# A decoder layer on one core: group 0's cross-attention a step later, small operations moved, the last expert by batches

## The edit

Six edits. (1) Group 0's cross-attention starts at step 18 instead of 17, and its eight transposed scores stand in steps 23 to 26 instead of 22 to 26. (2) From step 33 on ScalarE copies the maxima (mx) right behind the gate's tanh, and VectorE does the outputs (ot) and the maxima's remainder (MR) between the gated product and HT instead of behind HT and PTs. (3) ScalarE's high weight parts (WH) stand at the end of a step instead of before the copy to VT. (4) The first query product of a group waits for the low tokens (XTl) only ahead of its third matmul. (5) HT and the down product of the last expert are done by batches, the second batch's product in bank 5. (6) Its sums, statistics, rstd and outputs follow by batches too.

```diff
@@ -52,9 +52,9 @@
 Q_STEP = lambda g: Y_STEP(g) + (0 if g == NG - 1 else 1)
-X_STEP = lambda g: Y_STEP(g) + (7 if g == NG - 1 else 6)
+X_STEP = lambda g: Y_STEP(g) + (7 if g in (0, NG - 1) else 6)
 SX_AT = (0, 0, 1, 2, 2, 3, 3, 4)
-ST_AT = lambda g: (5, 5, 6, 6, 7, 7, 8, 8) if g == NG - 1 else (5, 5, 6, 6, 7, 8, 9, 9)
+ST_AT = lambda g: (5, 5, 6, 6, 7, 7, 8, 8) if g in (0, NG - 1) else (5, 5, 6, 6, 7, 8, 9, 9)
 SX_STEP = lambda x: X_STEP(x // UG) + SX_AT[x % UG]
@@ -563,9 +563,11 @@
                     if END_STEP(grp) + 1 == n:
-                        pool.wait_ge(s["last_var"], grp + 1)
-                        gb = slice(GB * grp, GB * grp + GB)
-                        g.tensor_tensor(RS[:, gb], VE[:, gb], HALF[:, gb], ALU.pow).then_inc(s["last_rstd"], 1)
+                        width = 1 if grp == NG - 1 else GB
+                        for i in range(GB // width):
+                            pool.wait_ge(s["last_var"], grp + 1 + i)
+                            gb = slice(GB * grp + i, GB * grp + i + width)
+                            g.tensor_tensor(RS[:, gb], VE[:, gb], HALF[:, gb], ALU.pow).then_inc(s["last_rstd"], 1)
 
@@ -598,6 +600,14 @@
                              scale=float(DH) ** -0.5).then_inc(s["qs_done"], 1)
+
+            def maxima_high(n):
+                for kind, i in setup_items(n):
+                    if kind == "mx":
+                        act.wait_ge(s["mt_full"], i + 1)
+                        if i >= 2:
+                            act.wait_ge(m_in[i - 2], 16 * PARTS)
+                        a.activation(MXT[:, i % 2, 0, :], shared("mx", i)[0:H, 0:P], ACT.Copy).then_inc(s["mxh_done"], 1)
 
@@ -620,6 +630,8 @@
                                  ACT.Tanh, scale=0.5).then_inc(s["tanh_done"], 1)
+                if n >= F0:
+                    maxima_high(n)
                 f = n - F0 - 2
@@ -650,25 +662,14 @@
                         tokens_high(i)
-                for w in range(NW):
-                    if W_STEP(w) == n:
-                        act.wait_ge(raw_in[w // 4], 16)
-                        if w == 4:
-                            act.wait_ge(s["wvl_done"], 2)
-                        es = slice(2 * (w % 4), 2 * (w % 4) + 2)
-                        a.activation(WH[w // 4][:, es, :], RAW[w // 4][:, es, :], ACT.Copy).then_inc(s["wh_done"], 1)
                 for k in value_stage(n):
...
                                  ACT.Copy).then_inc(s["v_done"], 1)
-                for kind, i in setup_items(n):
-                    if kind == "mx":
-                        act.wait_ge(s["mt_full"], i + 1)
-                        if i >= 2:
-                            act.wait_ge(m_in[i - 2], 16 * PARTS)
-                        a.activation(MXT[:, i % 2, 0, :], shared("mx", i)[0:H, 0:P], ACT.Copy).then_inc(s["mxh_done"], 1)
+                if n < F0:
+                    maxima_high(n)
                 for m in range(NU):
@@ -697,6 +698,13 @@
                         a.activation(OT[:, b % 2, :], bank[PX_BANK][:, :], ACT.Copy).then_inc(s["px_read"], 1)
+                for w in range(NW):
+                    if W_STEP(w) == n:
+                        act.wait_ge(raw_in[w // 4], 16)
+                        if w == 4:
+                            act.wait_ge(s["wvl_done"], 2)
+                        es = slice(2 * (w % 4), 2 * (w % 4) + 2)
+                        a.activation(WH[w // 4][:, es, :], RAW[w // 4][:, es, :], ACT.Copy).then_inc(s["wh_done"], 1)
 
@@ -819,6 +827,21 @@
 
+            def small_items(n):
+                for kind, i in setup_items(n):
+                    if kind == "ot":
+                        heads = shared("ot", i)[:, :].rearrange("q (h c) -> q h c", h=H)
+                        dve.wait_ge(s["ot_full"], i + 1)
+                        link(v.reciprocal(XR[:, :], heads[:, :, XH]))
+                        v.tensor_tensor(NUM[:, :].rearrange("q (h d) -> q h d", h=H), heads[:, :, 0:XH],
+                                        XR[:, :, None].broadcast_to([P, H, XH]), ALU.mult).then_inc(s["num_done"], 1)
+                    elif kind == "mx":
+                        dve.wait_ge(s["mxh_done"], i + 1)
+                        if i:
+                            dve.wait_ge(s["mt_done"], i)
+                        v.tensor_tensor(MR[:, :], shared("mx", i)[0:H, 0:P], MXT[:, i % 2, 0, :],
+                                        ALU.subtract).then_inc(s["mxr_done"], 1)
+
             for n in range(STEPS):
@@ -863,33 +886,31 @@
                         tokens_low(i)
+                if n >= F0:
+                    small_items(n)
                 if 0 <= f < NF:
...
                         dve.wait_ge(s["dn_full"], f - 1)
-                    v.tensor_tensor(HT[:, f % 2, :, :].rearrange("i c t -> i (c t)"), u_bank(f)[:, :], gated,
-                                    ALU.mult).then_inc(s["hu_done"], 1)
+                    if f < LAST:
+                        v.tensor_tensor(HT[:, f % 2, :, :].rearrange("i c t -> i (c t)"), u_bank(f)[:, :], gated,
+                                        ALU.mult).then_inc(s["hu_done"], 1)
+                    else:
+                        for half in range(GB):
+                            c = slice(half * P, (half + 1) * P)
+                            v.tensor_tensor(HT[:, f % 2, :, c], u_bank(f)[:, :].rearrange("i (c t) -> i c t", c=2)[:, :, c],
+                                            SG[:, f % 2, :, c], ALU.mult).then_inc(s["hu_done"], 1)
                 k = n - PT_LAG
...
                     v.tensor_copy(PTs[:, k % 4, :], shared("pt", k)[:, :]).then_inc(s["pt_done"], 1)
+                if n < F0:
+                    small_items(n)
                 for kind, i in setup_items(n):
-                    if kind == "ot":
-                        heads = shared("ot", i)[:, :].rearrange("q (h c) -> q h c", h=H)
-                        dve.wait_ge(s["ot_full"], i + 1)
-                        link(v.reciprocal(XR[:, :], heads[:, :, XH]))
-                        v.tensor_tensor(NUM[:, :].rearrange("q (h d) -> q h d", h=H), heads[:, :, 0:XH],
-                                        XR[:, :, None].broadcast_to([P, H, XH]), ALU.mult).then_inc(s["num_done"], 1)
-                    elif kind == "mx":
-                        dve.wait_ge(s["mxh_done"], i + 1)
-                        if i:
-                            dve.wait_ge(s["mt_done"], i)
-                        v.tensor_tensor(MR[:, :], shared("mx", i)[0:H, 0:P], MXT[:, i % 2, 0, :],
-                                        ALU.subtract).then_inc(s["mxr_done"], 1)
-                    elif kind == "rt":
+                    if kind == "rt":
                         route(i, 0)
@@ -963,16 +984,17 @@
                     if END_STEP(grp) == n and grp == NG - 1:
-                        dve.wait_ge(s["dn_full"], NF)
-                        dve.wait_ge(s["y_acc"], LAST)
+                        last_bank = shared("dn", LAST), bank[PX_BANK]
                         for half, b in enumerate(bs):
-                            ins = v.scalar_tensor_tensor(Z[:, b, :], shared("dn", LAST)[:, half * D:(half + 1) * D],
-                                                         WT[:, grp, half, E - 1:E], Z[:, b, :], ALU.mult, ALU.add)
-                        link(ins)
-                        for b in bs:
-                            ins = v.bn_stats(BST[:, b, :], Z[:, b, :])
-                        mark(ins)
-                    if END_STEP(grp) + 1 == n:
+                            dve.wait_ge(s["dn_full"], NF + half)
+                            if half == 0:
+                                dve.wait_ge(s["y_acc"], LAST)
+                            link(v.scalar_tensor_tensor(Z[:, b, :], last_bank[half][:, half * D:(half + 1) * D],
+                                                        WT[:, grp, half, E - 1:E], Z[:, b, :], ALU.mult, ALU.add))
+                            link(v.bn_stats(BST[:, b, :], Z[:, b, :]))
+                            link(v.bn_aggr(BMV[:, b, :], BST[:, b, :]))
+                            v.tensor_scalar(VE[:, b:b + 1], BMV[:, b, 1:2], EPS, None, ALU.add).then_inc(s["last_var"], 1)
+                    if END_STEP(grp) + 1 == n and grp < NG - 1:
                         dve.wait_ge(s["dve_link"], chain[0])
@@ -980,8 +1002,8 @@
                     if END_STEP(grp) + 2 == n:
-                        dve.wait_ge(s["last_rstd"], grp + 1)
-                        for b in bs:
+                        for half, b in enumerate(bs):
+                            dve.wait_ge(s["last_rstd"], grp + 1 + (half if grp == NG - 1 else 0))
                             v.tensor_scalar(OUT[:, b, :], Z[:, b, :], BMV[:, b, 0:1], RS[:, b:b + 1], ALU.subtract,
@@ -1021,8 +1043,9 @@
                 to = room("t", t)
-                if not keys and u == 0:
-                    pe.wait_ge(s["xtl_done"], grp + 1)
+                first = not keys and u == 0
+                if first:
+                    pe.wait_ge(s["xth_done"], grp + 1)
```

(16 more changed lines are left out.)

## The computation

```python
x = _layernorm(x + self_attention(x, ln_gamma, ln_beta, Wq, Wk, Wv, Wo))  # 16 heads of 64, 4 groups of 256 tokens
x = _layernorm(x + cross_attention(ctx_2048, x, b, seq_len))              # 16 heads of 8, per batch, bias, key mask

def _L0_ffn_ref(hidden_states, router_w, gate_w, up_w, down_w):           # 8 experts of width 256, top 2
    probs = jax.nn.softmax(flat @ router_w.T)
    topk_prob, topk_idx = jax.lax.top_k(probs, 2)
    topk_prob = topk_prob / jnp.sum(topk_prob, axis=-1, keepdims=True)
    for e in range(E):
        w_e = jnp.sum(topk_prob * (topk_idx == e), axis=-1)
        g = jax.nn.silu(flat @ gate_w[e].T)
        u = flat @ up_w[e].T
        out = out + w_e[:, None] * (g * u @ down_w[e].T)
x = _layernorm(x + ffn(x))
```

## Where the time went without the edit

| | |
|---|---|
| median of 3 runs | 253.86 us |
| profiled execution | 250.98 us |
| its span | 249.2 us |
| TensorE (PE) busy | 226.4 us, 91% |
| VectorE (DVE) busy | 180.4 us, 72% |
| ScalarE (ACT) busy | 135.6 us, 54% |
| GpSimd (POOL) busy | 109.8 us, 44% |
| chain that ended last | PE 63%, DVE 14%, DMA 7%, issue 5%, ACT 5%, POOL 3% |
| mean granted TensorE clock | 0.998 |

### Its profile

How to read it: one execution, slowest core, us unless ns; L and a number is a source line. 1 busy time by engine, 2 the same in 40 slices (tenths; PEclk the granted TensorE clock), 3 DMA queues, 4 the chain that set the end, 5 groups by cost and what they waited for, 6 DMA issues and landing times.

```text
span 249.2 us, 6463 instructions
## 1 busy us (share of the span) xinstructions
PE 226.4 (91%) x2360; PEld 203.7 (82%) x2360; DVE 180.4 (72%) x471; ACT 135.6 (54%) x467; POOL 109.8 (44%) x159
## 2 busy tenths in 40 slices
PE   7789999999699889999878998999999899999991
PEld 7678888989589679888557887999798888999981
DVE  2498777798656974596984799855999468868863
ACT  3479467678535486773655433565453565444550
POOL 2386598547823756162453012541224322432432
PEclk9999999999999999999999999999999999999999
DMA  4995021367610015012034030330000000000000
GB/s 136 333 414 216 26 72 30 89 153 248 155 39 3 0 38 159 4 18 83 1 85 109 3 102 0 102 97 0 3 3 22 7 0 3 1 24 0 3 22 22
DMA packets 17704, 17.61 MB, mean 71 GB/s; under 512 B 3262, under 2 KB 16072, under 8 KB 16712
## 3 DMA queue, kind: packets, MB, share of 16 engines
q1 hardware_dynamic: 16808, 16.66, 22.5%
q10 hardware_dynamic: 864, 0.53, 0.7%
HBM read 11.69 MB, written 5.25 MB: 68 GB/s over the span
## 4 chain that ended last, share of the span: by engine, by line
PE 63%; DVE 14%; DMA 7%; issue 5%; ACT 5%; POOL 3%; SPq 1%; POOLq 0%; DVEq 0%; ACTq 0%
PE bank L1240 11%; PE bank L1005 10%; PE bank L1006 8%; PE bank L1007 8%; PE bank L1011 6%; PE bank L1049 5%; PE bank L1088 4%; PE bank L1075 3%; PE bank L1221 3%; ACT EX L641 3%; PE bank L1204 3%; DMA q_rows<-QT 2%; DMA QP<-q_rows 2%; DVE NMX L825 2%; PE bank L1130 2%
## 5 line engine op out<-in xcount | busy, mean ns | idle before, releaser
L641 ACT ACTIVATE EX<-bank,NMX 128x128 f32<-128x128 f32 x128 | 45.7, 368 | 39.0 <-DVE NMX L825 38.9
L512 POOL TENSOR_TENSOR EX<-EX,RCP 128x512 f32<-128x512 f32 x32 | 33.5, 1048 | 41.1 <-DVE RCP L927 40.8
L621 ACT ACTIVATE SG<-bank 128x512 f32<-128x512 f32 x32 | 19.1, 598 | 39.0 <-PE bank L1007 39.0
L1240 PE MATMUL bank<-WD,HT 128*128 128x128 f32 x256 | 35.1, 280 | 2.0 <-DVE MR L890 1.0
L1240 PEld LDWEIGHTS bank<-WD,HT 128*128 128x128 f32 x256 | 31.2, 191 | 3.6 <-DVE HT L871 2.5
L523 POOL TENSOR_TENSOR Z<-WY,Z 128x256 f32<-128x256 f32 x27 | 19.7, 729 | 32.6 <-ACT WY L634 32.6
L851 DVE SCALAR_TENSOR_TENSOR SG<-SG,bank 128x512 f32<-128x512 f32 x32 | 21.9, 684 | 16.5 <-ACT SG L621 16.4
L878 DVE COPY PTs<-bank 128x512 f32<-128x512 f32 x32 | 22.0, 689 | 13.0 <-PE bank L1011 12.9
L818 DVE TENSOR_REDUCE NMX<-bank 128x4 f32<-128x512 f32 x32 | 21.8, 682 | 9.8 <-PE bank L1130 9.8
L641 ACT ACTIVATION_READ_ACCUMULATOR EX<-bank,NMX 128x1 f32 x128 | 26.2, 205 | 0.0
L678 ACT ACTIVATE E<-bank 128x512 f32<-128x512 f32 x32 | 17.6, 594 | 12.9 <-PE bank L1204 12.9
(11 more groups left out here) (157 smaller groups left out, 594.7 us busy)
## 6 DMA issues: line engine op xcount, KB each, us to landing
k_rows<-KT SPq DMA_DIRECT2D x12, 192.0 KB, 4.0
KP<-k_rows SPq DMA_DIRECT2D x4, 576.0 KB
q_rows<-QT SPq DMA_DIRECT2D x12, 192.0 KB, 2.4
QP<-q_rows SPq DMA_DIRECT2D x4, 576.0 KB
RAWG<-in_L_ffn_gate_w SPq DMA_DIRECT2D x1, 1024.0 KB, 9.9
RAWU<-in_L_ffn_up_w SPq DMA_DIRECT2D x1, 1024.0 KB, 11.8
WD<-in_L_ffn_down_w SPq DMA_DIRECT2D x1, 1024.0 KB, 10.8
WV<-in_L_attn_Wv SPq DMA_DIRECT2D x1, 512.0 KB, 8.0
```

Source lines behind the costliest of these rows:

```text
L512: g.tensor_tensor(e, e, RCP[:, n % 4, :, None].broadcast_to([P, HU, P]), ALU.mult).then_inc(s["p_norm"], 1)
L641: ins = a.activation(EX[:, n % 3, j * P:(j + 1) * P], bank[S_BANK[n % 3]][:, j * P:(j + 1) * P], ACT.Exp, bias=NMX[:, n % 4, j:j + 1], acc ...
L1240: ins = mm(to[:, h2 * D:(h2 + 1) * D], HT[:, f % 2, i, h2 * P:(h2 + 1) * P], WD[:, e, i, :], start=i == 0, stop=i == 1)
```

## Measured

Run time went down by 2.4%.

The kernel after takes 247.47 us (median of 6 runs, 246.58 to 247.92) against 253.56 us before (6 runs, 252.52 to 254.65). The ratio is 0.976, with a 95% interval of 0.9725 to 0.9794. That is 6.1 us less; 3.9 us were forecast. The profiled execution took 247.48 us with a span of 245.7 us, so it is an ordinary one. Hence the two traces differ by only 3.5 us in span, and 2.6 us of the gain are in no row of the trace that the prediction was read from.

The account below looks back on a forecast made before the run. TensorE, busy 91% of the span, was taken as the bound, with about 23 us idle to win. Terms 2.4 + 0.8 + 0.7 + 0.5 + 0.5 = 4.9 us, 3.9 us kept: 250.0 us, range 247.8 to 252.4.

Parts of the forecast that it names:

- The wait for the query rows: TensorE, first cross-attention scores of group 0: about 2.4 us of a 2.85 us wait filled with the rest of step 17.
- What comes back: Waits removed return in part at the next engine, VectorE being loaded in the same steps: 3.9 of 4.9 us kept.
- Small operations ahead of the gated product: Expert steps: maxima and outputs ahead of HT give back 0.7 us of TensorE's 1.0 us wait behind MR.
- Weight parts last: ScalarE, steps 12 to 26: copy of VT starts 0.5 us earlier, saving 0.8 of TensorE's 1.9 us wait for VT.
- The first product: First query product of a group: two products needing only high tokens hide 0.5 us of 0.7 us behind XTl.
- The last expert by batches: Kernel's end, a 5.0 us chain from HT to last OUT: the first half runs ahead by batches, saving 0.5 us.
- The way in which it could have been slower: Slower case, 255.5 us: VectorE's maxima late in steps 23 to 26, and down products held; slower by over 0.5%: chance 0.05.
- Small operations that hold down products: Part of the slower case: small operations ahead of HT hold the down product in some ten expert steps, 0.4 us each.

## Afterwards

### Why the prediction was right in its direction and 2.5 us short

The main cause is the move of group 0's cross-attention by a step, with its transposed scores packed into one step fewer. With that edit alone the kernel took 249.43 us against 253.11, which is 3.8 us by the ratio of 0.9851; with all the other edits and not this one it took 251.19 us, 2.6 us less than before. The forecast was 250.0 us, and 247.47 us were measured.

**The wait for the query rows: right in place, mis-sized.** This is the step that failed. The forecast was that 2.4 us of a 2.85 us wait would be filled with the rest of step 17. In the trace after, 0.63 us of the wait is left, so 2.2 us were filled; but the edit was worth 3.8 us in the times. The sum went by one profiled execution of 250.98 us and was taken off a median of 253.86 us, as if both were the same course. In a second profile of the kernel before (span 251.7 us) the wait is 3.26 us, and TensorE's granted clock falls to 0.55 and 0.60 in the two stretches of 2 us that follow it. The 16 scores there take 2.08 us instead of 1.16, and 1.4 us are lost behind the wait. So the wait was worth 2.6 + 1.4 = 4.0 us in such a run, and not 2.4. A further wait of 0.77 us for a DMA, at 104 us, is in that profile too and gone with the move. Of four traces in which the wait is left unfilled three have the drop (waits of 3.10, 3.26 and 3.33 us), and the one that the forecast was read from is the fourth.

That the idle time brings the low clock was tried by itself. With 24 idle matmuls put into the wait, and nothing else changed, the clock stayed at 1.00 and the 1.4 us behind the wait were gone in the trace, although work had been added; the whole kernel gained 0.8 us (ratio 0.9969, interval 0.9938 to 0.9999). The move removes the idle time: in the trace after, the granted clock is 1.00 from 60 to 140 us. It does not keep the clock up everywhere: in the trace with the move alone it fell to 0.57 for 4 us at 128 us.

The Trainium skill, page TensorE: Matmul & The Clock Gate, section "HAM oscillation — how this bites in real kernels", tells of a kernel whose work after each long wait for a DMA starts at the lower clock. The second profile of before agrees, with 3.26 us of wait and 0.55 behind it; the first, with 2.85 us of wait and 1.00 behind it, shows that it can also go without.

**What comes back: right in kind, too small.** The forecast kept back 1.0 us for waits that return at VectorE. The trace shows them: TensorE's waits for the norms went from 1.6 to 3.3 us and one of 0.97 us for maxima is new, all in steps 20 to 36. By the starts of VectorE's maxima in the self-attention, the kernel after is 0.44 us ahead of the first profile of before in step 17, 4.30 us in step 25 and 5.12 us in step 27, and then 2.25 us in step 28: 2.9 us come back at once. More was won ahead of that, too: 4.7 us between steps 17 and 27, where the forecast had 2.4 + 0.8 us. That its net of 3.9 us lies near the 3.5 us by which the two traces differ is in part luck.

**Small operations ahead of the gated product: right in kind, low.** 0.7 us were forecast, for the one wait behind MR. Alone this edit gave a ratio of 0.9967 (0.8 us, interval 0.9928 to 1.0005, so the times do not exclude nothing at all). In the traces the waits of down products went from 1.0 us for MR and 0.5 us for the outputs (NUM) to 0.3 and none, which is 1.2 us.

**Weight parts last: high.** 0.8 us were forecast. With all edits but the schedule, the one wait for VT in such a step went from 0.91 to 0.39 us, which is 0.5 us. With the schedule edit alone that wait is gone already, so in the whole change this edit adds nothing that the traces show.

**The first product: high.** 0.5 us were forecast. The first maxima of VectorE start at 12.24 us in the second profile of before and at 11.98 us after, 0.3 us.

**The last expert by batches: high.** 0.5 us were forecast; from the last gated product to the end of the span it is 245.7 - 238.08 = 7.6 us after and 249.2 - 241.26 = 7.9 us before, 0.3 us.

**The way in which it could have been slower.** Denser steps on VectorE were named as the danger. They do cost waits there, about 1 us by step 31, but they are what makes the move possible. With the move and without the packing the kernel took 257.61 us, ratio 1.0135. The first expert then waits 0.97 us for the norm of batch 1, ScalarE stands 5.29 us for the router's weights, and TensorE runs at a clock of 0.52 and 0.62 in two stretches of 6 us. Small operations that hold down products, the other danger named, did not come true: those waits fell.

What stays open is how the 2.6 us between the first profile of before and its ordinary runs divide over runs. The second profile has 1.4 us for the clock, 0.4 us for the longer wait and 0.8 us for another DMA wait at 104 us. Runs of before at a mean clock of 0.99 also take 253 us, so the clock alone is not all of it. Nor does the mean of a run say where the clock was low: the 0.994 of the trace after comes from its last 4 us, where TensorE has nothing left to do. Why the clock fell at the start of the experts in the trace with the schedule alone and not in the trace after, with the same waits ahead of it, is open too.

### What to carry to other kernels

Compare the profiled execution's own time with the timed median before taking a sum from its rows: here it was 2.9 us below the median, and the rows lacked a clock drop that most runs probably had. A wait of TensorE of about 3 us can be worth more than its length, here 1.4 us more, when the work behind it starts at the lower clock; look at the granted clock of the stretches behind it, and fill such a wait with work that is due anyway. When a stage is moved later, find the next stage that needs its last result and pack the steps so that this result does not move: here that decided between 2.4% faster and 1.35% slower.

### What the runs showed of the hardware that was not expected

The granted clock did not follow the length of one wait. It stayed at 1.00 behind 2.85 us of idle time and fell behind 3.10, 3.26 and 3.33 us, but it also fell behind a wait of 1.22 us at the start of the experts (0.67 over 4 us) and behind one of 1.68 us at 104 us (0.50 to 0.68). With waits of 0.77 and 1.03 us shortly before, it fell to 0.57 for 4 us in the kernel with the schedule alone, and with 0.76 and 1.03 us at the same place it stayed at 1.00 in the kernel after. 24 idle matmuls of 1.50 us, with 1.75 us of idle time left after them, were enough to keep it at 1.00. The matmuls of 128 columns took 0.06 us each there; at the start of the kernel, on the same operands, 44 of them take 4.87 us, 0.11 us each (3.99 us in the trace after), while the granted clock of the profile reads 1.00 there as well.
